# Two causal key blocks weighted together, and SyncE's stores and loads of a two-layer attention kernel reordered

**Profiler page.** The page is one execution under the profiler, slowest core; times in us unless marked ns, Lnnn a source line. Parts: engine busy times, 40 slices in busy tenths (PEclk is TensorE's granted clock), DMA queues, the critical chain, the costliest instruction groups (busy, mean ns, idle before and its releaser), DMA issues.

```text
span 1262.4 us, 20708 instructions
## 1 busy us (share of the span) xinstructions
PE 1198.5 (95%) x6941; PEld 668.1 (53%) x6941; DVE 886.9 (70%) x1988; ACT 655.5 (52%) x1273; POOL 412.7 (33%) x585
## 2 busy tenths in 40 slices
PE   6999999999999999999999998999979999989988
PEld 4645555555545545455455554555535555555556
DVE  5675856767887768767677875887758577567343
ACT  3165655656664566555655443544435645645523
POOL 1142532103330153212421334454235543433410
PEclk9999999999999999999999998999989999989999
DMA  6756565486433662345632466344565363363220
GB/s 209 235 141 193 160 180 168 123 264 166 117 95 88 192 186 64 85 127 174 174 85 73 119 182 190 87 113 127 170 180 126 79 182 80 79 172 71 78 86 34
DMA packets 136596, 172.01 MB, mean 136 GB/s; under 512 B 31124, under 2 KB 61460, under 8 KB 136492
## 3 DMA queue, kind: packets, MB, share of 16 engines
q1 hardware_dynamic: 136492, 170.70, 48.5%
HBM read 93.01 MB, written 76.55 MB: 134 GB/s over the span
## 4 chain that ended last, share of the span: by engine, by line
PE 76%; DVE 7%; DMA 5%; issue 3%; SPq 3%; ACT 3%; POOL 1%; DVEq 0%; ACTq 0%
PE st L1251 14%; PE o L1268 12%; PE d L80 8%; PE d L81 7%; PE d L82 7%; PE s L1233 7%; PE s L80 3%; DVE row_max L919 2%; PE s L1278 2%; PE s L81 2%; PE s L82 2%; DMA recs_dram<-recs 2%; ACT probs L1125 2%; PE d L1299 2%; PE d L1310 2%
## 5 line engine op out<-in xcount | busy, mean ns | idle before, releaser
L1125 ACT ACTIVATE probs<-st 128x512 f32<-128x512 f32 (+1 forms) x768 | 404.6, 582 | 310.8 <-PE st L1251 309.6
L919 DVE TENSOR_REDUCE row_max<-s 128x2 f32<-128x1024 f32 x256 | 305.2, 1212 | 51.5 <-PE s L1233 50.8
L1251 PE MATMUL st<-q_rows,k_rows 50*128 50x512 f32 (+3 forms) x1024 | 323.8, 415 | 10.5 <-DMA q_rows<-max_rows 4.0
L915 DVE CUSTOM_DVE_ANT_0 s<-s,const 128x128 f32<-128x128 f32 (+3 forms) x512 | 239.8, 514 | 108.4 <-PE s L1233 107.7
L1233 PE MATMUL s<-k_rows,q_rows 48*128 48x512 f32 (+3 forms) x1024 | 295.4, 402 | 16.1 <-DVE row_max L915 13.6
L1251 PEld LDWEIGHTS st<-q_rows,k_rows 50*128 50x128 f32 x1024 | 144.9, 185 | 252.1 <-ACT probs L1125 170.2
L1268 PE MATMUL o<-probs,v_all 128*17 128x512 f32 (+3 forms) x2048 | 229.6, 520 | 0.7 <-POOL probs L856 0.7
L1233 PEld LDWEIGHTS s<-k_rows,q_rows 48*128 48x128 f32 x1024 | 137.6, 186 | 23.8 <-DVE row_max L915 14.3
L855 POOL TENSOR_TENSOR gate<-const 128x1 f32<-128x1 f32 x128 | 25.7, 201 | 236.6 <-ACT probs L1125 166.2
L80 PE MATMUL d<-w_hi,xT_hi 128*128 128x512 f32 x216 | 91.4, 423 | 4.7 <-DVE xT_lo L1035 3.9
L1118 ACT ACTIVATE probs<-st 128x256 f32<-128x256 f32 (+1 forms) x128 | 57.9, 485 | 63.6 <-issue 44.0
(11 more groups left out here) (172 smaller groups left out, 1794.0 us busy)
## 6 DMA issues: line engine op xcount, KB each, us to landing
q_rows<-qk_parts SPq DMA_DIRECT2D x128, 192.0 KB, 3.5
k_rows<-qk_parts SPq DMA_DIRECT2D x128, 192.0 KB, 4.4
qk_parts<-stage_hi SPq DMA_DIRECT2D x32, 512.0 KB, 2.9
qk_parts<-stage_lo SPq DMA_DIRECT2D x64, 256.0 KB, 4.0
att_dram<-o_rows SPq DMA_DIRECT2D x64, 256.0 KB, 2.9
qk_parts<-stage_hi SPq DMA_DIRECT2D x64, 256.0 KB, 4.1
xa<-in_L_attn_x SPq DMA_DIRECT2D x32, 256.0 KB, 4.1
tmp<-att_dram SPq DMA_DIRECT2D x31, 256.0 KB
```

The costliest lines, as they stand in the source:

```text
L915: masked_max = dve.tensor_tensor_reduce(s_of, s_of, mask[:, T - n:T], 1.0, NEG, ALU.add, ALU.max, row_max[:, v % 2, qt, head:head + 1])
L919: dve.reduce_max(row_max[:, v % 2, qt, heads], scores(layer, i)[:, :, 0:n], AX_X).then_inc(s_max, 1)
L1125: act.activation(probs[:, i % 2, h, q0:T], st_bank[h % 2][:, q0:T], ACT.Exp, scale=SCALE)\
L1251: pe.matmul(st_bank[h % 2][:, into], k_rows[at:at + MAX_ROWS, v % 3, h // 2, k * P:(k + 1) * P], q_rows[at:at + MAX_ROWS, v % 3, h // 2, q ...
```

**Timings so far.**

| | before |
|---|---|
| time, median of 3 (lowest to highest) | 1269.12 us (1264.49 to 1270.38) |
| profiled execution, time / span | 1264.68 us / 1262.4 us |
| TensorE (PE) busy | 1198.5 us, 95% |
| VectorE (DVE) busy | 886.9 us, 70% |
| ScalarE (ACT) busy | 655.5 us, 52% |
| GpSimd (POOL) busy | 412.7 us, 33% |
| granted TensorE clock, mean | 0.988 of full |
| exponentials, 512 columns | 582 ns each |
| `weigh` matmuls, 2048 records | 229.6 us, 520 ns each, overlapping |
| chain that ended last | PE 76%, DVE 7%, DMA 5% |

**Computes.**

```python
x = x + _L0_attn_ref(_layernorm(x), qkvw, qkvb, ow, ob)      # softmax(q k^T / 4) v, then ow
x = x + _L0_ffn_ref(_layernorm(x), q_scales, q_vals, bias)   # x @ dequantized(W).T + bias
x = x + _L1_attn_ref(_layernorm(x), wq, wk, wv, wo)          # rotary, causal softmax
x = x + _L1_ffn_ref(_layernorm(x), k0, s0, k1, s1, k2, s2)   # relu twice, signs as weights
```

**Modification.** Where the exponentials of the causal layer go (`probs_place`): blocks 0 and 1 of a quad use the two buffers, and blocks 2 and 3 both use block 0's buffer, in columns 256 to 511 and 0 to 127; the next quad begins with the other buffer. `weigh` of block 2 leaves the slot of block 3 and is done in the slot after, just ahead of that of block 3. The reciprocals of every quad are stored one slot after they are made (slot 4v + 11, before mostly 4v + 13). On SyncE the final outputs (Y) are stored, and the layer's x is loaded, behind the placing of the maxima. The x for the last stage is loaded one slot earlier. The low halves of the hidden activations are made on VectorE in the last two stages, not only in the last, and behind the first pair of maxima. The transposes of the maxima come behind the first piece of dense work or the filler in some more slots.

```diff
--- before.py
+++ after.py
@@ -229,9 +229,7 @@
 
     if v == QUADS - 1:
         return 5, 6, 7
-    if v == QUADS - 9 or v > QUADS - 4:
-        return 7, 8, 9
-    return 7, 10, 11 if v + 1 in (QUADS - 9, QUADS - 3) else 13
+    return (7, 8, 9) if v == QUADS - 9 or v > QUADS - 4 else (7, 10, 11)
 
 
 SUMS_AT, RECS_AT, RECS_OUT_AT = ({4 * v + sums_slots(v)[i]: v for v in range(QUADS)} for i in range(3))
@@ -256,6 +254,16 @@
 def of_step(i):
 
     return i // (STEPS // 2), i // BATCH % B, i % BATCH // 8, i // QT % 2, i % QT
+
+
+def probs_place(i):
+
+
+    layer, _, _, _, k = of_step(i)
+    if not layer:
+        return i % 2, 0
+    base = i // QT % 2
+    return (1 - base if k == 1 else base), (0 if k == QT - 1 else k * P)
 
 
 def joined(i):
@@ -280,7 +288,7 @@
         return u.slot - 5
     if u.kind == "O":
         if u.stage == len(STAGES) - 1:
-            return LAST - 1 if u.n < QT - 1 else LAST + 4
+            return LAST - 2 if u.n < QT - 1 else LAST + 4
         return u.slot - (1 if u.layer else 6)
 
 
@@ -338,7 +346,7 @@
 
 def hurried(u):
 
-    return u.stage == len(STAGES) - 1
+    return u.stage >= len(STAGES) - 2
 
 
 def low_by_vector(u):
@@ -715,7 +723,8 @@
                     if s == LAST + 3:
                         load_recs(UNITS[LAST_GROUP])
                     for u in X_AT[s]:
-                        load_x(u)
+                        if u.layer == 0:
+                            load_x(u)
                     if s == FIRST - 2:
                         load_w0(0)
                         load_w0(1)
@@ -753,7 +762,7 @@
                     if s in ROWS_AT:
                         load_rows(ROWS_AT[s])
                     for u in DONE_AT[s - 1]:
-                        if u.kind in "FY":
+                        if u.kind == "F":
                             store_x(u)
                     if s in RECS_OUT_AT:
                         store_recs(RECS_OUT_AT[s])
@@ -761,6 +770,12 @@
                         store_attended(s // QT - 1)
                     if s % QT == 2 and 0 <= s + 2 < STEPS:
                         place_max((s + 2) // QT)
+                    for u in DONE_AT[s - 1]:
+                        if u.kind == "Y":
+                            store_x(u)
+                    for u in X_AT[s]:
+                        if u.layer == 1:
+                            load_x(u)
                     if s + 2 in PIECE_AT:
                         load_piece(PIECE_AT[s + 2])
 
@@ -850,7 +865,8 @@
 
                 def mask(i):
                     q0 = i % QT * P
-                    diagonal = probs[:, i % 2, :, q0:q0 + P]
+                    buf, at = probs_place(i)
+                    diagonal = probs[:, buf, :, at:at + P]
                     pool.wait_ge(exp_done, QH * i + QH)
                     pool.tensor_tensor(gate[:, i % 2:i % 2 + 1], zeros[:, 0, 0:1], zeros[:, 0, 1:2], ALU.add)
                     pool.affine_select(diagonal, diagonal, [[0, QH], [1, P]], ALU.is_ge, 0.0, base=0,
@@ -1056,10 +1072,11 @@
                     for u in DONE_AT[s - 1]:
                         if u.kind != "H":
                             evacuate(u)
-                        elif hurried(u):
-                            low_of_hidden(u)
                     if 0 <= s + LEAD < STEPS and not early:
                         pair_max(s + LEAD, 0)
+                    for u in DONE_AT[s - 1]:
+                        if u.kind == "H" and hurried(u):
+                            low_of_hidden(u)
                     if s in RECS_AT:
                         v = RECS_AT[s]
                         dve.wait_ge(sums_in, 16 * (v + 1))
@@ -1110,19 +1127,22 @@
                 def exponentials(i, pair):
                     layer, _, _, _, k = of_step(i)
                     q0 = k * P if layer else 0
+                    buf, begin = probs_place(i)
+
+                    left = i - 2 if layer and k == 0 else i - 1
                     if joined(i):
                         both = st_bank[pair][:, :].rearrange("p (u t) -> p u t", u=2)
                         act.wait_ge(st_tile, QH * i + pair + 3)
                         if pair == 0:
-                            wait(act, pv_done, i - 1)
-                        act.activation(probs[:, i % 2, pair:QH:2, q0:T], both[:, :, 0:T - q0], ACT.Exp, scale=SCALE)\
+                            wait(act, pv_done, left)
+                        act.activation(probs[:, buf, pair:QH:2, begin:begin + T - q0], both[:, :, 0:T - q0], ACT.Exp, scale=SCALE)\
                            .then_inc(exp_done, 2)
                         return
                     for h in (2 * pair, 2 * pair + 1):
                         act.wait_ge(st_tile, QH * i + h + 1)
                         if h == 0:
-                            wait(act, pv_done, i - 1)
-                        act.activation(probs[:, i % 2, h, q0:T], st_bank[h % 2][:, q0:T], ACT.Exp, scale=SCALE)\
+                            wait(act, pv_done, left)
+                        act.activation(probs[:, buf, h, begin:begin + T - q0], st_bank[h % 2][:, q0:T], ACT.Exp, scale=SCALE)\
                            .then_inc(exp_done, 1)
 
                 def evacuate(u):
@@ -1266,7 +1287,7 @@
                         pe.wait_ge(exp_done, QH * i + QH)
                     for h in range(QH):
                         mm = pe.matmul(o_bank[32 * h:32 * h + HD + 1, q0:T], v_all[:, gb % 3, k, 8 * g + QH * quad + h, :],
-                                       probs[:, i % 2, h, q0:T], start=k == 0, stop=k == QT - 1, skip_group_check=True)
+                                       probs[:, buf, h, begin:begin + T - q0], start=k == 0, stop=k == QT - 1, skip_group_check=True)
                     mm.then_inc(pv_done, 1)
 
                 def max_transpose(v):
@@ -1380,7 +1401,12 @@
                     if together and j < STEPS:
                         score_pair(j, 1)
                     if 0 < s <= STEPS:
-                        weigh(s - 1)
+                        layer, _, _, _, k = of_step(s - 1)
+
+                        if layer and k == QT - 1:
+                            weigh(s - 2)
+                        if not (layer and k == QT - 2):
+                            weigh(s - 1)
                     if 0 <= s < STEPS and not together:
                         shifted_tile(s, 2)
                     if 0 <= j < STEPS and not together:
@@ -1390,20 +1416,21 @@
 
 
                     turn = s % QT == 2 and 0 <= s + 2 < STEPS
-                    if turn and (s < CAUSAL or not CHUNKS[s]):
+                    if turn and s < CAUSAL and any(UNITS[c[0]].kind != "T" for c in CHUNKS[s]):
                         max_transpose((s + 2) // QT)
                         turn = False
                     if s in FILL_AT:
                         filler(*FILL_AT[s])
                     for idx, begin, end in CHUNKS[s]:
-                        if turn and UNITS[idx].kind != "T":
-                            dense(UNITS[idx], begin, begin + 1)
-                            begin = begin + 1
                         if turn:
+                            first = end if UNITS[idx].kind == "T" else begin + 1
+                            dense(UNITS[idx], begin, first)
                             max_transpose((s + 2) // QT)
-                            turn = False
+                            turn, begin = False, first
                         if begin < end:
                             dense(UNITS[idx], begin, end)
+                    if turn:
+                        max_transpose((s + 2) // QT)
 
                 pe.wait_ge(const_in, 16)
                 for s in range(FIRST, END + 1):
```

**Outcome.** Faster: a run takes 0.83% less time than it did.

| | before | after |
|---|---|---|
| time, median of 12 | 1267.40 us | 1256.24 us |
| lowest to highest | 1264.49 to 1270.38 us | 1251.43 to 1265.87 us |
| ratio after / before | | 0.9917, 95% interval 0.9893 to 0.9942 |
| profiled execution, time / span | 1264.68 / 1262.4 us | 1256.45 / 1253.6 us |
| VectorE waiting for the store of reciprocals, 640 to 1210 us | 22.2 us | 10.0 us |

The kernel became 0.8% faster, and its runs spread more than twice as wide as those of before. The last two lines tell more than the total: the first half became 14.1 us slower and the causal half, up to that late step, 20.6 us faster.

A forecast was written before the change was run, and what follows sets the result against it. The prediction took TensorE, busy for 95% of the span, to bound the kernel. Its terms, 6 + 10 + 1 + 1 = 18 us off 1269, were discounted to 16, giving 1253 us, range 1243 to 1265.

The forecast's parts named there:

- the two mechanisms that the prediction names: Causal half: a saving has to come from TensorE's matmul time or from its few named waits.
- the low halves on VectorE: Second to last stage: low halves go from GpSimd, 1.28 us, to VectorE, 0.70 us, worth about 1 us in all.
- The weighting: Third and fourth block's probability-value matmuls pay the fixed part once: 0.2 us for each of 32 quads, 6 us.
- The feared delay of block 0's exponentials: Later, longer weighting delays the exponentials of block 0 by 0.4 us in 32 quads; part of a feared 13 us cost.
- The reciprocals: Store moves two slots ahead of the next reciprocal: about 10 us of TensorE's 13.6 us waiting for row maxima back.
- SyncE's order: Load of x and last stores go behind the shifted maxima on SyncE: their 3.4 us wait shrinks by about 1 us.
- The feared other side: SyncE queues for the earlier-stored reciprocal, delaying maxima; with block 0's delayed exponentials 13 us, giving 1276 us; slower: 0.05.

**Why the direction and the size came out as predicted, and which step was missing.**

The prediction was 1253 us within 1243 to 1265 us, and 1256.24 us was measured. The sum behind it was 18 us of gains, cut to 16 because a wait that is removed often returns elsewhere. The real sum was 22.4 us of gains and 11 to 14 us of loss, and the loss was in no term of it. The direction came from the two mechanisms that the prediction names. That the total came out 3 us beside it is luck: the gains were put too low and the loss was left out, and the two errors cancel in part.

**The main cause of the gain: two parts, about equal.** With the joint weighting alone the kernel took 1256.39 us, 9.8 us less than before; with the early store of reciprocals alone 1257.32 us, 8.8 us less; with SyncE's other moves alone 1263.91 us, 2.3 us less. With all of the change except the move of the maxima's transposes it took 1243.73 us, 22.4 us less. The 1.5 us over the sum of the three are less than the interval of either term (22.4 us is known to 3 us). They leave room for the low halves on VectorE, 1 us expected, which were not run alone. In the kernel before TensorE waited 0.9 and 0.7 us for low halves made on GpSimd; after, these waits are gone and 0.7 us for one made on VectorE stand in their place, so 0.9 us at most.

**The main cause of what is missing: the transposes of the maxima.** Alone this move made the kernel 14.1 us slower, 1280.75 against 1266.68 us. Taken out of the changed kernel in the full-attention layer only, it gave back 1245.59 us against 1256.24 us. In ten slots of that layer the only dense work is a group of transposes of x, which has to wait for the one dense bank until VectorE has read it. The transposes of the maxima used to fill the end of that wait. Behind it, they add their own lateness to the next slot, through ScalarE's copy: 5.1 us for the bank and 4.5 us for the copy, both absent before, in the profile with the move alone, while the waits for the row maxima ahead of these transposes fell only from 6.8 to 1.6 us. The prediction described this move with the change and gave it no price. This is the step that failed. The trace of before held a part of the price: in the slot at 364 us TensorE's last tile ended at 363.96 us and VectorE's read of the bank at 365.18 us, 1.2 us later, and the transposes of the maxima ran from 364.73 us, within that time. The next slot began 1.86 us behind that last tile. After, the same stretch took 2.30 us, and 0.34 us for the copy followed, 0.8 us for the two.

**The weighting, 6 us expected, 9.8 measured.** The mechanism was right (a group of eight costs 0.2 us beside its columns, and the slot of block 0 has idle time, there for ScalarE: 0.39 us ahead of the weight load of the tile behind the short group), the size too small. The estimate charged the third block's columns at 0.21 us for each 128 in their new slot as well. In fact the slot of block 0 took 2.09 us from its first tile to the dense work with eight matmuls in it and 2.10 us with sixteen. The wait for the score banks hid all of the second eight, so the whole 0.55 us of the old group can go in an undisturbed quad, 17.6 us in 32 quads. (The program has 256 steps, 2 layers x 4 sequences x 8 quads x 4 key blocks; the 512 steps and 16 quads given ahead are wrong, the 32 causal quads are right.) In the profile with this part alone 21 of 31 quads became 0.54 to 0.69 us shorter, four not at all, and the causal layer 10.8 us. In the others waits took its place: those for transfers of the maxima grew from 3.4 to 4.6 us, for keys from 0.7 to 2.2 us, and for low halves made on GpSimd from 1.6 to 2.2 us. With 1.6 us for the clock (1140 to 1180 us was granted 0.96, before 1.00) that is about 5 of the missing 6 to 7 us. The feared delay of block 0's exponentials did not show: its slot took 4.14 us before and 4.15 us with this part alone.

The matmuls of a group of eight run at the same time: with 256 columns each, the next instruction starts 0.55 us after the first of them. Dense tiles of 512 columns follow each other at 0.23 us in the same trace, so eight of 256 one behind the other would need about 0.9 us, as an estimate from that. The Trainium skill, page "TensorE: Matmul & The Clock Gate", section "Part 3: Packing small matmuls — row/col tiling", says that matmuls on different tiles of the array run at the same time; the trace agrees with its 0.55 us.

**The reciprocals, 10 us expected, 8.8 measured.** The store moved from slot 4v + 13 to 4v + 11, and so from one slot ahead of the next reciprocal, in slot 4v + 14, to three. VectorE's waits for stores fell from 22.2 to 6.5 us. All 13.6 us of TensorE's waits for row maxima in the causal half went, a little more than expected, and 6.5 us came back as transfers: with this part alone TensorE waited 8.9 us for the transfer of the shifted maxima (3.4 before) and 1.7 us for keys (0.7 before). The longest of these transfers landed 5.8 us after SyncE began to issue it, against 2.6 us in the middle case. It stood behind six others and a stretch of full DMA engines (shares of 1.06 and 0.95), while the next sequence's rows are stored; which of the two delays it was not separated. In the kernel before it took 6.0 us, and the late store of reciprocals had hidden that. It had also been expected that the stretches at half clock would vanish with the gaps. They did not: the granted clock of 760 to 800, 920 to 960 and 1100 to 1140 us was 0.91, 0.91 and 0.87, before 0.91, 0.87 and 0.91.

**SyncE's order, 1 us expected, 2.3 measured.** The wait for the maxima's transfer fell from 3.4 to 1.3 us, but the one for keys grew by as much, from 0.7 to 2.8 us. In the profile the clock gave about 3.6 us back between 920 and 1160 us, so the step that was priced, a shorter wait, is not shown to be the gain. The feared other side, SyncE standing in its queue for the reciprocal it now stores earlier, did not come as a loss of time: the kernel with that store alone was faster.

**Why the runs spread.** In the kernel after, the executions with a mean granted clock of 0.990 to 0.993 took 1251.43 to 1253.72 us, those with 0.982 to 0.986 took 1258.31 to 1265.87 us. One hundredth of 1250 us is 12.5 us, so most of the spread of 14.4 us goes with the clock, though not all of it: 1258.31 us came at 0.982 and 1265.87 us at 0.985. The gap of 1.3 us ahead of the transposes of x is in both traces with the new place, but the clock did not fall behind it in both: in the profile of the kernel after it stood at 0.50 from about 370 to 380 us; in that with the move alone there was the same gap at 368 us and the clock stayed at 1.00, and fell instead between 520 and 560 us. The gap repeats, and what the clock adds to it differs from one execution to the next. The page "TensorE: Matmul & The Clock Gate" of the Trainium skill says in section "What's actually happening" that the array's clock has just two levels, 1.2 and 2.4 GHz, and is set by how busy the engine has been of late. The stretches agree on the levels, with their 0.50 and 1.00, and the intermediate values are means over both. On the second point they do not decide: the fall came in a stretch in which TensorE was busy for 2.80 of 4.00 us, and in the kernel with the move alone 2.51 of 4.00 us were followed by 1.00.

**What to carry to other kernels.**

List every hunk of a diff and give each a price, also the ones that look like housekeeping: here the largest single effect was a reordering of two small groups of transposes. Independent work that stood ahead of work with a late operand was a filler here; behind it, it left a bubble and passed its own lateness on. When a long wait is removed, look for what else would have been late in it, here the transfer of the maxima, and book only the difference.

**What the runs showed of the hardware that was not expected.**

- A gap of 1.3 us in TensorE's work was followed by about ten microseconds at half clock (368 to 384 us of the kernel after: 0.80, 0.50, 0.50, 0.92), with TensorE busy for all of the two middle stretches. The same gap at 368 us in the kernel with the move alone was followed by 1.00.
- A mean of 0.87 over 40 us is 5.2 us lost, four times the gap of 1.29 us that went before it.
- A small transfer behind full DMA engines took more than twice its usual time: in the kernel with the early store alone the maxima, issued from 767.73 us on behind DMA shares of 1.06 and 0.95, landed 5.8 us later, where the median of the 64 quads is 2.6 us. The three slowest of these took 5.8 to 6.8 us.
